# Attention scores as three products in 64-row tiles, in batches of three node groups

## The chip, the cores and the metric

The kernel runs on one core of a Trainium2 chip. The metric is the device time of one execution in microseconds (us). Engines are named as the profile names them: PE is TensorE (PEld its weight loads), ACT is ScalarE, DVE is VectorE, POOL is GpSimd, SP is the queue that starts the loads. PSUM is the memory that PE writes; it has 8 banks of 128 x 512 fp32.

## The reference, cut to what matters

Input is x (3072 nodes x 128 features) and a 3072 x 3072 adjacency matrix. After a first graph step come two attention blocks, then cosine similarities with a top 3, then two Chebyshev layers with layer norms. The change lies in the attention blocks, which are

```python
for b in range(BLOCKS):            # 2
    q = split_heads(x @ wq[b].T)   # 2 heads of 64 features
    k = split_heads(x @ wk[b].T)
    v = split_heads(x @ wv[b].T)
    score = jnp.tanh(jnp.einsum('hnd,hmd->hnm', q, k))
    att = jnp.einsum('hnm,hmd->hnd', score, v)
    att = att.transpose(1, 0, 2).reshape(N, H)
    x = x + jax.nn.relu(att @ ffn_w[b].T + ffn_b[b])
```

## The kernel before

It is one program with five engine queues written out by hand; each queue runs in order, and semaphores alone tie them together. The stages are: the front (first graph step, with keys and values of block 0 made on the side), the attention section (two blocks), the cosine and top 3 stage, and four passes over the adjacency matrix.

**The attention section.** A block runs over 6 tiles of 512 query nodes (`TW`), and each tile over 24 groups of 128 key nodes (`BLOCKS`). For one group PE makes the scores of both heads, each 128 key nodes x 512 queries in a PSUM bank of its own (`score`, lines 791 and 792); ACT takes the tanh of both banks in one instruction (`tanh_tile`, line 513) into `probs` in SBUF; PE then weighs the values with them (`weigh`, line 798), adding up in bank 6, head 0 in partitions 0 to 63 and head 1 in 64 to 127. Three pairs of banks (`SLOTS`) hold scores, so `score` of group g waits for the tanh of group g-3 (`tanh_done`), and `weigh` of g waits for the tanh of g.

**Precision.** A query or key q is split in a high part and a low part, both of type fp32r; scores are sums of products of the parts. Before the change `k_split[b][h]` holds, for one head, the high part of the keys in partitions 0 to 63 and the low part in 64 to 127, and `q_hi[h]` and `q_lo[h]` hold the same 64 features twice, in both halves. One product over 128 rows with `q_hi` gives high x high + low x high, the second with `q_lo` gives high x low + low x low. `weigh` is a plain fp32 matmul, which the hardware takes as two instructions; so each `weigh` call is four PE instructions for its two heads, and each side product below is two or, in four pieces, eight.

**Order on PE.** Two groups of scores ahead: scores of g+2 and g+3, then weighing of g and g+1. At the end of a tile weighing 20 to 23 comes in one row of four, and the next tile begins with four groups of scores before its first weighing. Between the batches stand side products into bank 7: `feed` (line 807), `keys` (827), `values` (832), `queries` (839), the transposes `y_to_rows` and `unit_to_columns` (707), and in the first tile of block 0 `last_gate`, `last_f1` and `last_h2`. There are 49 of these in the section, four in most tiles. Each stands between a weighing and the scores after it. Tiles 1 to 4 of a block are one hardware loop (`Fori`).

**Splitting on ACT and DVE.** `q_hi_of` on ACT makes four copies of 64 x 512 for a query tile, `q_lo_of` on DVE four subtractions; `k_hi_of` and `k_lo_of` make two each. They go through the helpers `copy` (line 417) and `sub` (line 1038). In the front, `kv0_of` on ACT and `k0_lo_of` on DVE do this for the keys of block 0, once for each of 5 tiles; the first query tile (line 839) is made at the end of the front, and the first score waits for its four subtractions. The front's own work is `high_part` on ACT (`hi_front`, line 417), `low_part` on DVE (`lo_front`, line 1038), products on PE (690 to 692), and once in a tile the sum `sum_stage` on DVE (line 1066), for which PE waits at line 741.

Of the kernel before, what the change touches and what calls it, by code (L numbers as in the profile page):

```python
# [23 lines left out]
P = 128  # L24
# [8 lines left out]
N = 3072  # L33
TW = 512
# [11 lines left out]
SLOTS = 3  # L46
BANKS = 8
# [17 lines left out]
def gnn_kernel(nc, x_rows_d, x_cols_d, adj_t, w_h, w_hf, wq, wk, wv, ffn_w, ffn_b, cheb_w, cheb_b, out):  # L65
    with ExitStack() as ctx:
# [54 lines left out]
        def at(name, kb, width, dt=F32):  # L121
# [3 lines left out]
        k_split = [[at(f"k_split{b}{h}", 36 * b + 12 * h, N, F32R) for h in range(HEADS)] for b in range(LAYERS)]  # L125
# [8 lines left out]
        q_hi = [at(f"q_hi{h}", 72 + 24 * h, N, F32R) for h in range(HEADS)]  # L134
        q_lo = [at(f"q_lo{h}", 84 + 24 * h, N, F32R) for h in range(HEADS)]
        probs_all = at("probs", 128, SLOTS * HEADS * TW)
        probs = [probs_all[:, s * HEADS * TW:(s + 1) * HEADS * TW] for s in range(SLOTS)]

# [64 lines left out]
            tanh_done: SLOTS, probs_used: SLOTS, cos_kept: BANKS, index_done: 2, exp_done: 2,  # L203
# [211 lines left out]
        def _(act):  # L415
# [91 lines left out]
            def tanh_tile(b, t, after):  # L507
                for g in range(BLOCKS):
# [4 lines left out]
                    act.activation(probs[s], ps[:, HEADS * s * TW:HEADS * (s + 1) * TW], ACT.Tanh).then_inc(  # L513
# [3 lines left out]
            for b in range(LAYERS):  # L517
# [3 lines left out]
                def first(g):  # L521
                    f = last_tile[b]
                    if b == 0 and g == 4:
                        last_gate_of(f)
                    if b == 0 and g == 13:
# [3 lines left out]
                    if b == 1 and g == 9:  # L529
                        k_hi_of(1, TILES - 1, f + 1)  # L530
                    if g == 19:
# [4 lines left out]
                def tile_t(t):  # L536
                    f = job_f(b, t - 1)

                    def later(g):
                        if g == 5:  # L540
                            relu_of(b, t - 1, f)
                        if b == 0 and g == 9:
                            k_hi_of(1, t - 1, f + 1)
                        if b == 1 and g == 15:
                            unit_hi_of(t - 1, f + 2)
                        if g == 19 and not isinstance(t, int):
                            q_hi_of(t + 1, f + 3)
                        if g == 19 and isinstance(t, int) and b == 0:
# [131 lines left out]
        def _(pe):  # L680
# [57 lines left out]
            def gate_of(tau):  # L738
# [5 lines left out]
                pe.wait_ge(k0_lo, 2 * tau + CREDIT)  # L744
# [716 lines left out]
```

## Time and profile before

| | |
|---|---|
| median of 3 runs | 1437.3 us (1435.91 to 1438.19) |
| span of the profiled execution | 1435.7 us; no time of its own is listed beside the span, so the span stands for it |
| PE busy | 1334.4 us, 93% |
| ACT / DVE / POOL busy | 903.8 us, 63% / 780.8 us, 54% / 194.4 us, 14% |
| attention section (first to last score and weighing) | about 177.6 to 777 us of the span |

The profiled execution's span lies 1.6 us under the median and 0.2 us under the fastest of the three runs. To read it: busy shares are means over stages with different limits; in the slices of the page a digit is tenths of a slice of 35.9 us. PEclk is the granted clock of TensorE, of which 1.00 is 2.4 GHz and 0.50 is 1.2 GHz. Matmuls are pipelined: a record lasts longer than the distance to the next start, so distances between starts, or the pieces of the chain of waits, tell what one costs.

### The profile page before, as it was taken

Reading aid. Unit: us, or ns where it says so; the run is one execution under the profiler, and the core shown is the slowest. Engines: PE = TensorE matmul, PEld = TensorE weight load, DVE = VectorE, ACT = ScalarE, POOL = GpSimd, SP = SyncE. Lnnn points to the kernel's source line nnn. Section 1 sums busy time; section 2 is a strip of 40 time slices with the busy share of each in tenths; the row PEclk is TensorE's granted clock in tenths of the full one; section 3 lists DMA queues with packets and bytes.
Section 4 is the critical chain, followed back from the end, with each engine's and each line's share of the span. In section 5 each row is a group of like instructions: output and inputs, shape, how many; then the busy total and the mean of one; then the engine's idle time right before and its main releaser. Section 6 shows DMA issues by size and latency. Waiting matters only on the chain.

```text
span 1435.7 us, 17993 instructions
## 1 busy us (share of the span) xinstructions
PE 1334.4 (93%) x5520; PEld 865.8 (60%) x5520; DVE 780.8 (54%) x885; ACT 903.8 (63%) x1080; POOL 194.4 (14%) x251
## 2 busy tenths in 40 slices
PE   8999899999999999999998877667999999999994
PEld 7677654545445455545554655433788778888773
DVE  5777611101111111111111999897888889888994
ACT  3676555555555555555554988762777777777672
POOL 0400000000000000000000358883000000000332
PEclk9999999999999999999999989988999999999997
DMA  7688300000000100000000510015998989999992
GB/s 269 220 280 278 128 0 1 0 0 0 0 0 0 45 0 8 8 0 7 7 8 0 206 27 24 26 53 180 338 327 304 315 308 315 344 334 320 309 318 84
DMA packets 57748, 193.62 MB, mean 135 GB/s; under 512 B 7344, under 2 KB 11184, under 8 KB 57392
## 3 DMA queue, kind: packets, MB, share of 16 engines
q1 hardware_dynamic: 53632, 184.24, 36.8%
q0 software_dynamic: 2784, 6.30, 1.5%
q10 hardware_dynamic: 1296, 2.62, 0.5%
q8 instruction: 19, 0.31, 0.1%
q14 instruction: 17, 0.14, 0.0%
HBM read 189.99 MB, written 3.15 MB: 135 GB/s over the span
## 4 chain that ended last, share of the span: by engine, by line
PE 79%; DVE 8%; POOL 7%; issue 3%; DMA 1%; ACT 1%; SPq 0%; ACTq 0%; DVEq 0%; POOLq 0%
PE ps L798 19%; PE ps L791 11%; PE ps L690 10%; PE ps L692 10%; PE ps L691 10%; PE ps L792 9%; DVE top_i L1289 3%; DVE top_v L1287 3%; POOL gather L369 3%; POOL plane_x L389 1%; PE ps L707 1%; POOL exp_stage L384 1%; PE ps L839 1%; PE ps L807 1%; PE ps L725 1%
## 5 line engine op out<-in xcount | busy, mean ns | idle before, releaser
L513 ACT ACTIVATE probs<-ps 128x1024 f32<-128x1024 f32 x288 | 291.5, 1024 | 266.4 <-PE ps L792 150.4
L417 ACT ACTIVATE hi_cheb<-raw_cheb 128x1024 fp32r<-128x1024 f32 x253 | 266.1, 1059 | 100.5 <-PE ps L692 68.5
L1038 DVE TENSOR_TENSOR lo_cheb<-raw_cheb,hi_cheb 128x1024 fp32r<-128x1024 f32 x253 | 307.5, 1240 | 39.9 <-ACT hi_cheb L417 34.6
L798 PE MATMUL ps<-probs,v_rows 128*64 128x512 f32 x1152 | 276.3, 604 | 0.0
L791 PE MATMUL ps<-q_hi,k_split 128*128 (+1 forms) x576 | 251.0, 436 | 4.2 <-DVE q_lo L1038 4.2
L792 PE MATMUL ps<-q_lo,k_split 128*128 (+1 forms) x576 | 227.8, 395 | 0.0
L791 PEld LDWEIGHTS ps<-q_hi,k_split 128*128 128x128 f32 x576 | 109.1, 189 | 98.8 <-issue 57.8
L798 PEld LDWEIGHTS ps<-probs,v_rows 128*64 128x64 f32 x1152 | 70.9, 136 | 136.5 <-issue 98.0
L792 PEld LDWEIGHTS ps<-q_lo,k_split 128*128 128x128 f32 x576 | 109.4, 190 | 27.3 <-issue 7.7
L690 PE MATMUL ps<-hi_cheb,a_hi 128*128 128x512 f32 x288 | 118.3, 411 | 0.0
L1038 DVE TENSOR_TENSOR q_lo<-ps,q_hi 64x512 f32 (+1 forms) x48 | 33.0, 688 | 148.8 <-ACT q_hi L417 148.3
L323 POOL TENSOR_TENSOR inv_norm<-squares,half_power 128x4 f32 (+1 forms) x7 | 10.2, 1462 | 763.4 <-DVE squares L1153 728.0
L692 PE MATMUL ps<-hi_cheb,a_lo 128*128 128x512 f32 x288 | 112.7, 391 | 0.0
L691 PE MATMUL ps<-lo_cheb,a_hi 128*128 128x512 f32 x288 | 112.4, 390 | 0.0
L940 PE MATMUL ps<-unit_hi,block_split 128*128 128x512 f32 x144 | 67.4, 468 | 46.8 <-ACT cos_rows L417 44.2
L690 PE MATMUL ps<-hi_cheb,z_hi 128*128 128x512 f32 x264 | 104.9, 397 | 1.2 <-DVE lo_cheb L1038 1.2
L1038 DVE TENSOR_TENSOR lo_front<-raw_front,hi_front 128x1024 fp32r<-128x1024 f32 x72 | 88.4, 1264 | 30.2 <-ACT hi_front L417 30.2
L692 PE MATMUL ps<-hi_cheb,z_lo 128*128 128x512 f32 x264 | 103.0, 390 | 0.0
L691 PE MATMUL ps<-lo_cheb,z_hi 128*128 128x512 f32 x264 | 102.9, 390 | 0.0
L417 ACT ACTIVATE hi_front<-raw_front 128x1024 fp32r<-128x1024 f32 x72 | 74.5, 1056 | 39.1 <-PE ps L692 35.7
L417 ACT ACTIVATE cos_rows<-ps 128x512 f32<-128x512 f32 x144 | 74.0, 633 | 22.1 <-DVE top_i L1289 9.7
L1287 DVE MAX8 top_v<-cos_rows 128x8 f32<-128x3072 f32 x24 | 80.4, 3350 | 1.8 <-ACT cos_rows L417 1.7
(157 smaller groups left out, 1796.2 us busy)
## 6 DMA issues: line engine op xcount, KB each, us to landing
raw_cheb<-in_adj_t SPq DMA_DIRECT2D x264, 512.0 KB, 5.2
raw_front<-in_adj_t SPq DMA_DIRECT2D x72, 512.0 KB, 4.8
adj_kept<-in_adj_t SPq DMA_DIRECT2D x6, 512.0 KB, 9.3
plane_x<-in_x_cols SPq DMA_DIRECT2D x6, 256.0 KB, 5.1
xh<-in_x_rows SPq DMA_DIRECT2D x1, 1536.0 KB, 10.5
plane_x<-in_x_rows ACTq DMA_DIRECT2D x1, 1536.0 KB, 6.6
y_scratch<-y_rows SPq DMA_DIRECT2D x6, 256.0 KB, 2.3
out_rows<-out_stage POOLq DMA_DIRECT2D x6, 256.0 KB, 4.7
```

The costliest lines, as they stand in the source:

```text
L369: pool.indirect_dma_start(gather[:, (j % GATHERS) * TOP + k, :], None, y_dram[:, :], bass.IndirectOffsetOnAxis(ap=top_i[:, j * 8 + k:j * 8 ...
L417: return act.activation(dst, src, ACT.Copy)
L513: act.activation(probs[s], ps[:, HEADS * s * TW:HEADS * (s + 1) * TW], ACT.Tanh).then_inc(tanh_done, 1)
L690: pe.matmul(dst, zh[:, zj], hi[:, part], start=(j == 0), stop=False)
L691: pe.matmul(dst, zh[:, zj], lo[:, part], start=False, stop=False)
L692: mm = pe.matmul(dst, zl[:, zj], hi[:, part], start=False, stop=(j == BLOCKS - 1))
L791: pe.matmul(dst, kb, q_hi[h][:, tile(t)], start=True, stop=False)
L792: mm = pe.matmul(dst, kb, q_lo[h][:, tile(t)], start=False, stop=True)
L798: mm = pe.matmul(bank(6)[h * DH:(h + 1) * DH, :], v_rows[b][:, g * P + h * DH:g * P + (h + 1) * DH], probs[g % SLOTS][:, h * TW:(h + 1) * TW],
L940: pe.matmul(dst, hi, unit_hi[:, nodes], start=True, stop=False)
L1038: return dve.tensor_tensor(out=dst, in0=a, in1=b.bitcast(F32), op=ALU.subtract)
L1287: dve.max(top, cos_rows[j % 2][:, :]).then_inc(top_done, 1)
```

## The change

Each head's scores become three products (high x high, high x low, low x high; low x low is dropped). Both heads' parts now lie in one tensor, head 0 in partitions 0 to 63 and head 1 in 64 to 127, so each product has 64 rows, and the two heads' products, which stand next to each other, use different halves of the array's rows and different banks. PE alternates between three groups of scores and three of weighing, with scores one batch ahead. `probs` gets six buffers in place of three; PSUM keeps its three slots. The splits become one instruction of 128 x 512 each. The tile loop on PE is written out rather than a hardware loop (ACT and DVE keep theirs). Side products move to the new batches.

```diff
--- before.py
+++ after.py
@@ -44,6 +44,8 @@
 DH = P // HEADS
 LAYERS = 2
 SLOTS = 3
+PROBS = 2 * SLOTS
+BATCHES = BLOCKS // SLOTS
 BANKS = 8
 TOP = 3
 GATHERS = 10
@@ -122,7 +124,8 @@
             return nc.alloc_sbuf_tensor_at(name, [P, width], dt, offset=base + kb * KB)
-        k_split = [[at(f"k_split{b}{h}", 36 * b + 12 * h, N, F32R) for h in range(HEADS)] for b in range(LAYERS)]
+        k_hi = [at(f"k_hi{b}", 36 * b, N, F32R) for b in range(LAYERS)]
+        k_lo = [at(f"k_lo{b}", 36 * b + 12, N, F32R) for b in range(LAYERS)]
         v_rows = [at(f"v_rows{b}", 36 * b + 24, N) for b in range(LAYERS)]
         xh = cols(at("xh", 36, 2 * N)[:, :], 2 * P)
@@ -131,10 +134,9 @@
         lo_front = [at(f"lo_front{i}", 100 + 4 * i, CW, F32R) for i in range(SPLITS)]
         h0_hi, h0_lo = at("h0_hi", 116, N, F32R), at("h0_lo", 128, N, F32R)
-        q_hi = [at(f"q_hi{h}", 72 + 24 * h, N, F32R) for h in range(HEADS)]
-        q_lo = [at(f"q_lo{h}", 84 + 24 * h, N, F32R) for h in range(HEADS)]
-        probs_all = at("probs", 128, SLOTS * HEADS * TW)
-        probs = [probs_all[:, s * HEADS * TW:(s + 1) * HEADS * TW] for s in range(SLOTS)]
+        q_hi, q_lo = at("q_hi", 72, N, F32R), at("q_lo", 84, N, F32R)
+        probs_all = at("probs", 96, PROBS * HEADS * TW)
+        probs = [probs_all[:, s * HEADS * TW:(s + 1) * HEADS * TW] for s in range(PROBS)]
         y_rows = at("y_rows", 0, N)
@@ -456,8 +458,7 @@
             def kv0_of(tau):
                 act.wait_ge(kv_ready, 2 * tau + CREDIT + 1)
-                for h in range(HEADS):
-                    copy(k_split[0][h][0:DH, tile(tau)], bank(7)[h * DH:(h + 1) * DH, :]).then_inc(k0_hi, 1)
+                copy(k_hi[0][:, tile(tau)], bank(7)).then_inc(k0_hi, 1)
                 act.wait_ge(kv_ready, 2 * tau + CREDIT + 2)
                 copy(v_rows[0][:, tile(tau)], ps[:, tile(tau)]).then_inc(v0_kept, 1)
@@ -494,15 +495,11 @@
             def k_hi_of(b, tau, job):
                 act.wait_ge(side_ready, job + 1)
-                for h in range(HEADS):
-                    copy(k_split[b][h][0:DH, tile(tau)], bank(7)[h * DH:(h + 1) * DH, :]).then_inc(k_hi_kept, 1)
+                copy(k_hi[b][:, tile(tau)], bank(7)).then_inc(k_hi_kept, 1)
             def q_hi_of(t, job):
                 act.wait_ge(side_ready, job + 1)
-                for h in range(HEADS):
-                    for z in range(2):
-                        copy(q_hi[h][z * DH:(z + 1) * DH, tile(t)],
-                             bank(7)[h * DH:(h + 1) * DH, :]).then_inc(q_hi_kept, 1)
+                copy(q_hi[:, tile(t)], bank(7)).then_inc(q_hi_kept, 1)
             def tanh_tile(b, t, after):
                 for g in range(BLOCKS):
@@ -510,7 +507,7 @@
                     act.wait_ge(scores_ready, BLOCKS * (TILES * b + t) + g + 1)
                     act.wait_ge(probs_used, BLOCKS * (TILES * b + t) + g + 1)
-                    act.activation(probs[s], ps[:, HEADS * s * TW:HEADS * (s + 1) * TW], ACT.Tanh).then_inc(
+                    act.activation(probs[g % PROBS], ps[:, HEADS * s * TW:HEADS * (s + 1) * TW], ACT.Tanh).then_inc(
                         tanh_done, 1)
                     after(g)
@@ -785,11 +782,12 @@
             def score(b, t, g):
                 pe.wait_ge(tanh_done, BLOCKS * (TILES * b + t) + g + 1)
-                for h in range(HEADS):
-                    dst = bank(HEADS * (g % SLOTS) + h)
-                    kb = k_split[b][h][:, g * P:(g + 1) * P]
-                    pe.matmul(dst, kb, q_hi[h][:, tile(t)], start=True, stop=False)
-                    mm = pe.matmul(dst, kb, q_lo[h][:, tile(t)], start=False, stop=True)
+                terms = ((k_hi[b], q_hi), (k_hi[b], q_lo), (k_lo[b], q_hi))
+                for i, (k, q) in enumerate(terms):
+                    for h in range(HEADS):
+                        half = slice(h * DH, (h + 1) * DH)
+                        mm = pe.matmul(bank(HEADS * (g % SLOTS) + h), k[half, g * P:(g + 1) * P],
+                                       q[half, t * TW:(t + 1) * TW], start=(i == 0), stop=(i == len(terms) - 1))
                 mm.then_inc(scores_ready, 1)
             def weigh(b, t, g):
@@ -797,7 +795,7 @@
                 for h in range(HEADS):
                     mm = pe.matmul(bank(6)[h * DH:(h + 1) * DH, :],
                                    v_rows[b][:, g * P + h * DH:g * P + (h + 1) * DH],
-                                   probs[g % SLOTS][:, h * TW:(h + 1) * TW],
+                                   probs[g % PROBS][:, h * TW:(h + 1) * TW],
                                    start=(g == 0), stop=(g == BLOCKS - 1))
                 mm.then_inc(probs_used, 1)
@@ -850,83 +848,83 @@
...
-                score(b, 0, 0)
-                score(b, 0, 1)
-                for g in range(0, BLOCKS, 2):
-                    f = last_tile[b]
+                def score_batch(t, k):
+                    for g in range(k * SLOTS, (k + 1) * SLOTS):
+                        score(b, t, g)
+                def weigh_batch(t, k):
+                    for g in range(k * SLOTS, (k + 1) * SLOTS):
+                        weigh(b, t, g)
+                score_batch(0, 0)
...
                 def tile_t(t):
                     f = job_f(b, t - 1)
                     pe.wait_ge(side_done, f)
-                    score(b, t, 0)
-                    score(b, t, 1)
-                    for g in range(0, BLOCKS, 2):
-                        if g == 2:
+                    score_batch(t, 0)
+                    for k in range(BATCHES):
+                        if k == 1:
                             feed(b, t - 1, f)
-                        if g == 6 and b == 0:
+                        if k + 1 < BATCHES:
+                            score_batch(t, k + 1)
+                        if k == 0:
+                            pe.wait_ge(att_kept, CREDIT + TILES * b + t)
+                        if k == 2 and b == 0:
                             keys(1, f + 1)
-                        if g == 6 and b == 1:
+                        if k == 2 and b == 1:
                             y_to_rows(f + 1)
-                        if g == 10 and b == 0:
+                        if k == 3 and b == 0:
                             values(1, f + 2)
-                        if g == 12 and b == 1:
+                        if k == 4 and b == 1:
                             unit_to_columns(t - 1, f + 2)
-                        if g == 16 and not isinstance(t, int):
+                        if k == 5 and t < TILES - 1:
                             queries(b, t + 1, f + 3)
-                        if g == 16 and isinstance(t, int) and b == 0:
+                        if k == 5 and t == TILES - 1 and b == 0:
                             queries(1, 0, first_q[1])
-                        if g + 2 < BLOCKS:
-                            score(b, t, g + 2)
-                            score(b, t, g + 3)
-                        if g == 0:
-                            pe.wait_ge(att_kept, CREDIT + TILES * b + t)
-                        weigh(b, t, g)
-                        weigh(b, t, g + 1)
-                with pe.Fori(1, TILES - 1) as t:
+                        weigh_batch(t, k)
+                for t in range(1, TILES):
                     tile_t(t)
-                tile_t(TILES - 1)
             def cosines(q, i, tiles):
@@ -1119,11 +1115,8 @@
             def k_lo_of(b, tau, n):
-                for h in range(HEADS):
-                    dve.wait_ge(k_hi_kept, 2 * n + h + 1)
-                    k = k_split[b][h]
-                    ins = sub(k[DH:P, tile(tau)], bank(7)[h * DH:(h + 1) * DH, :], k[0:DH, tile(tau)])
-                ins.then_inc(side_done, 1)
+                dve.wait_ge(k_hi_kept, n + 1)
+                sub(k_lo[b][:, tile(tau)], bank(7), k_hi[b][:, tile(tau)]).then_inc(side_done, 1)
             def v_of(b, tau, job):
                 dve.wait_ge(side_ready, job + 1)
@@ -1131,13 +1124,8 @@
             def q_lo_of(t, n):
-                for h in range(HEADS):
-                    dve.wait_ge(q_hi_kept, 4 * n + 2 * h + 2)
-                    for z in range(2):
-                        part = slice(z * DH, (z + 1) * DH)
-                        ins = sub(q_lo[h][part, tile(t)], bank(7)[h * DH:(h + 1) * DH, :], q_hi[h][part, tile(t)])
-                ins.then_inc(side_done, 1)
+                dve.wait_ge(q_hi_kept, n + 1)
+                sub(q_lo[:, tile(t)], bank(7), q_hi[:, tile(t)]).then_inc(side_done, 1)
             def rows_of(tau, job):
```

The instruction order on PE, early in the first tile of block 0. Before: scores of two groups, four weighing matmuls (two groups x two heads), a side product (line 818, `last_f1`), and scores again. Names end in a buffer number: `q_hi_72` and `q_lo_74` are head 0, `q_hi_73` and `q_lo_75` head 1.

```order
L791 MATMUL ps<-q_hi_72,k_split_49 128x512
L792 MATMUL ps<-q_lo_74,k_split_49 128x512
L791 MATMUL ps<-q_hi_73,k_split_50 128x512
L792 MATMUL ps<-q_lo_75,k_split_50 128x512
L798 MATMUL ps<-probs,v_rows_53 64x512 x4
L818 MATMUL ps<-sum_stage,whf_s 128x512
L791 MATMUL ps<-q_hi_72,k_split_49 128x512
L792 MATMUL ps<-q_lo_74,k_split_49 128x512
L791 MATMUL ps<-q_hi_73,k_split_50 128x512
L792 MATMUL ps<-q_lo_75,k_split_50 128x512
```

After the change, at the same place, three groups of scores (a row with x2 is head 0 and head 1), a side product (line 820, `last_h2`), and six weighing matmuls (three groups x two heads):

```order
L789 MATMUL ps<-q_hi,k_hi_49 128x512 x2
L789 MATMUL ps<-q_lo,k_hi_49 128x512 x2
L789 MATMUL ps<-q_hi,k_lo_51 128x512 x2
L789 MATMUL ps<-q_hi,k_hi_49 128x512 x2
L789 MATMUL ps<-q_lo,k_hi_49 128x512 x2
L789 MATMUL ps<-q_hi,k_lo_51 128x512 x2
L789 MATMUL ps<-q_hi,k_hi_49 128x512 x2
L789 MATMUL ps<-q_lo,k_hi_49 128x512 x2
L789 MATMUL ps<-q_hi,k_lo_51 128x512 x2
L820 MATMUL ps<-plane_x,wh_s 128x512
L796 MATMUL ps<-probs,v_rows_53 64x512 x6
```

A group of scores went from four matmuls over 128 rows to six over 64 rows, and a batch from two groups to three. A side product stood between a weighing and the scores after it; now most stand between scores and the weighing after them. At the start of a tile nothing stands between its first two batches of scores, so six groups of scores run in a row there (eighteen such x2 rows), where four did.

On ACT, where the front ends and the section begins, the loop's last key copies and the first query copies before:

```order
L417 ACTIVATE k_split_50<-ps 64x512
L461 REGISTER_ALU
L417 REGISTER_ALU
L417 ACTIVATE v_rows_53<-ps 128x512
L471 REGISTER_ALU
L471 COMPARE_AND_BRANCH
L417 ACTIVATE q_hi_72<-ps 64x512 x2
L417 ACTIVATE q_hi_73<-ps 64x512 x2
```

and after:

```order
L419 ACTIVATE k_hi_49<-ps 128x512
L462 REGISTER_ALU
L419 REGISTER_ALU
L419 ACTIVATE v_rows_53<-ps 128x512
L472 REGISTER_ALU
L472 COMPARE_AND_BRANCH
L419 ACTIVATE q_hi<-ps 128x512
```

Two key copies became one and four query copies one; the subtractions on DVE go the same way.

## Rows read from the trace of the kernel before

**Rows 1.** The page, part 1: busy us, share, instructions
```profile
PE 1334.4 (93%) x5520; PEld 865.8 (60%) x5520; DVE 780.8 (54%) x885; ACT 903.8 (63%) x1080; POOL 194.4 (14%) x251
```

**Rows 2.** Engines by stretch: length, then busy us (records) of each, PEclk, DMA, GB/s
```profile
171.50:176.50 5.00, 1.13 (x2) 0.30 (x2) 2.45 (x4) 2.36 (x4) 0.00 (x0) 1.00 0.01 3
176.50:183.40 6.90, 5.84 (x14) 4.58 (x15) 0.99 (x2) 2.37 (x3) 0.00 (x0) 0.51 0.00 0
...
190.00:777.00 587.00, 587.00 (x2428) 293.73 (x2426) 82.50 (x126) 327.94 (x358) 5.04 (x5) 1.00 0.01 5
```

**Rows 3.** Groups in 184 to 777 us: busy, mean ns, idle before, releasers
```profile
L513 ACT ACTIVATE probs<-ps 128x1024 f32<-128x1024 f32 x286 | 289.5, 1024 | 261.9 <-PE ps L792 145.9 <-PE ps L798 115.5
```

**Rows 4.** The chain of waits over one tile: start us, us, what
```profile
279.40 3.58 PE ps L798 x16
282.98 0.43 PE ps L791
283.41 0.23 PE ps L792
...
286.61 0.23 PE ps L792
286.84 1.87 PE ps L798 x8
288.70 1.06 PE ps L807 x2
...
329.44 3.58 PE ps L798 x16
```

**Rows 5.** PE and ACT in order, start of a tile: start us, us, engine
```profile
282.91 0.50 PE L791 MATMUL ps<-q_hi,k_split 128*128 x1
283.02 0.19 PEld L792 LDWEIGHTS ps<-q_lo,k_split 128*128 128x128 f32 x1
...
283.25 0.39 PE L792 MATMUL ps<-q_lo,k_split 128*128 x1
283.25 0.19 PEld L791 LDWEIGHTS ps<-q_hi,k_split 128*128 128x128 f32 x1
...
283.71 0.40 PE L792 MATMUL ps<-q_lo,k_split 128*128 x1
...
284.14 2.86 ACT L513 ACTIVATE probs<-ps 128x1024 f32<-128x1024 f32 x3 [2.61 <-PE ps L792]
...
286.45 0.39 PE L792 MATMUL ps<-q_lo,k_split 128*128 x1
```

**Rows 6.** The first weighing of a batch: its two heads, their loads
```profile
500.10 0.39 PE L792 MATMUL ps<-q_lo,k_split 128*128 128x512 f32 x1
500.42 0.65 PE L798 MATMUL ps<-probs,v_rows 128*64 128x512 f32 x2
...
500.42 0.20 PEld L798 LDWEIGHTS ps<-probs,v_rows 128*64 128x64 f32 x4 [0.36 <-issue]
```

**Rows 7.** The chain of waits: `values`, eight instructions with 128 columns each
```profile
506.26 1.09 PE ps L832 x8
```

**Rows 8.** In order: from the first queries to the first score
```profile
173.40 2.44 ACT L417 ACTIVATE q_hi<-ps 64x512 fp32r<-64x512 f32 x4 [5.05 <-PE ps L839]
174.71 2.79 DVE L1038 TENSOR_TENSOR q_lo<-ps,q_hi 64x512 fp32r<-64x512 f32 x4 [2.52 <-ACT q_hi L417]
...
177.56 0.79 PE L791 MATMUL ps<-q_hi,k_split 128*128 128x512 f32 x1 [4.19 <-DVE q_lo L1038]
```

**Rows 9.** The front, one tile's end in order; then waits, 40 to 189 us
```profile
98.75 1.21 ACT L417 ACTIVATE k_split<-ps 64x512 f32 x2 [1.13 <-PE ps L754]
99.49 1.41 DVE L1038 TENSOR_TENSOR k_split<-ps,k_split 64x512 f32 x2 [0.61 <-ACT k_split L417]
...
100.47 2.94 ACT L417 ACTIVATE hi_front<-raw_front 128x1024 fp32r<-128x1024 f32 x3
...
PE ps L741 <- DVE sum_stage L1066: 4.0, 5, 1.0
```

More of the change, by code:

```diff
@@ L522, in first @@
                     f = last_tile[b]
-                    if b == 0 and g == 4:
+                    if b == 0 and g == 5:
                         last_gate_of(f)
-                    if b == 0 and g == 13:
+                    if b == 0 and g == 14:
                         k_hi_of(0, TILES - 1, f + 3)
@@ L528, in first @@
                         relu_of(0, TILES - 1, f)
-                    if b == 1 and g == 9:
+                    if b == 1 and g == 11:
                         k_hi_of(1, TILES - 1, f + 1)
-                    if g == 19:
+                    if g == 20:
                         q_hi_of(1, second_q[b])
@@ L541, in later @@
                             relu_of(b, t - 1, f)
-                        if b == 0 and g == 9:
+                        if b == 0 and g == 11:
                             k_hi_of(1, t - 1, f + 1)
-                        if b == 1 and g == 15:
+                        if b == 1 and g == 17:
                             unit_hi_of(t - 1, f + 2)
-                        if g == 19 and not isinstance(t, int):
+                        if g == 20 and not isinstance(t, int):
                             q_hi_of(t + 1, f + 3)
-                        if g == 19 and isinstance(t, int) and b == 0:
+                        if g == 20 and isinstance(t, int) and b == 0:
                             q_hi_of(0, first_q[1])
@@ L852, in _ @@
             pe.wait_ge(agg_kept, TILES)
-            pe.wait_ge(k0_lo, 2 * (TILES - 1) + CREDIT)
+            pe.wait_ge(k0_lo, TILES - 1 + CREDIT)
             pe.wait_ge(v0_kept, TILES - 1)
@@ L866, in _ @@
+                f = last_tile[b]
+                for k in range(BATCHES):
                     if b == 0:
-                        if g == 2:
+                        if k == 1:
                             last_gate(f)
-                        if g == 6:
+                        if k == 2:
                             last_f1(f + 1)
-                        if g == 8:
+                    else:
+                        if k == 1:
+                            feed(0, TILES - 1, f)
+                    if k == 4 and b == 1:
+                        values(1, f + 2)
+                    if k == 5:
+                        pe.wait_ge(side_done, second_q[b])
+                    if k + 1 < BATCHES:
+                        score_batch(0, k + 1)
+                    if k == 0:
+                        pe.wait_ge(att_kept, CREDIT + TILES * b)
+                    if b == 0:
+                        if k == 2:
@@ L872, in _ @@
                             last_h2(f + 2)
-                        if g == 10:
+                        if k == 3:
                             keys(0, f + 3)
-                        if g == 14:
+                        if k == 4:
                             values(0, f + 4)
                     else:
-                        if g == 2:
-                            feed(0, TILES - 1, f)
-                        if g == 6:
+                        if k == 2:
                             keys(1, f + 1)
-                        if g == 10:
-                            values(1, f + 2)
@@ L884, in _ @@
[L884 removed]
+                    if k == 5:
                         queries(b, 1, second_q[b])
[L886 to L895 removed]
+                    weigh_batch(0, k)
@@ L1085, in k0_lo_of @@
             def k0_lo_of(tau):
-                for h in range(HEADS):
-                    dve.wait_ge(k0_hi, 2 * tau + h + 1)
-                    k = k_split[0][h]
-                    sub(k[DH:P, tile(tau)], bank(7)[h * DH:(h + 1) * DH, :], k[0:DH, tile(tau)]).then_inc(k0_lo, 1)
+                dve.wait_ge(k0_hi, tau + 1)
+                sub(k_lo[0][:, tile(tau)], bank(7), k_hi[0][:, tile(tau)]).then_inc(k0_lo, 1)
             for c in range(SPLITS, CHUNKS):
```

23 lines of the change are left out of this document (8 added, 15 removed).

## The prediction

> **What bounds the kernel now.** The page first: PE is busy 93% of the span [rows 1]. The change lies in the attention section, so next the busy times by stretch: from 190 to 777 us PE is busy for all of the 587.0 us, at a granted clock of 1.00, while ACT is busy 327.9 us and DVE 82.5 us [rows 2]. PE's own work sets this section, and 288 tanh instructions of 1.02 us wait mostly for PE [rows 3]. The chain of waits says what each piece of PE's work costs. One tile lasts 329.44 - 279.40 = 50.04 us. In it a score matmul costs (286.61 - 283.41) / 14 = 0.229 us, a group four of them. Eight weighing instructions (two groups) take 1.87 us and sixteen 3.58, so four more groups' worth of pairs cost (3.58 - 1.87) / 4 = 0.43 us a pair, and each batch has 1.87 - 4 x 0.43 = 0.15 us on top. The first score matmul after a weighing takes 0.43 in place of 0.23: 0.20 us on top [rows 4]. A side product is 1.06 us, of which the same 0.20 is the entry after weighing: 0.86 net; `values` is 1.09, net 0.89 [rows 4, 7]. The sum of a tile: 96 x 0.229 = 22.0, 48 x 0.43 = 20.6, 11 batches x 0.35 = 3.9, four side products 3.5, together 50.0, as measured. So nothing waits, and the tile is a count of starts.
>
> **Can two 64-row products run at once?** This decides everything. The trace has no 64-row product. The nearest row is weighing, whose heads use two 64-column halves: its first two records, 0.64 us each, lie together within 0.65 us, and four weight loads within 0.20 us [rows 6]. The two heads there run side by side, and one call for two heads costs two passes, not four. I take it that row halves do the same: the two heads read different partitions and write different banks. A pair then costs what one 128-row product costs now, 0.23 us. Bounds: 0.215 (a weighing pair is 0.43 for an instruction of two passes of 512 columns) and, if the two weight loads go one behind the other, about 0.24 (loads start 0.11 apart when nothing holds them, 282.91 and 283.02 [rows 5], twice that is 0.22, with 0.02 of handover). If they do not run at once, a pair costs 0.46.
>
> A load need not wait for the product before it: a score's load starts at 283.25, in the same 10 ns as the product before it on the same rows [rows 5]. The Trainium skill (TensorE: Matmul & The Clock Gate, Part 3, The mechanism) says that a weight load overlaps a running matmul only when the row group differs. By this trace that does not hold for full-height products, and by that rule each pair would wait for its load, which is the rival "loads in the open" below.
>
> **The change part by part**, against the span of 1435.7 us.
> 1. Scores: 288 groups x one start fewer x 0.23 = -66.2 us. (Four matmuls become three pairs.)
> 2. Batches: a tile had 11 score and 11 weighing batches, it has 7 and 7 (eight of each, but the first two of scores and the last two of weighing run together). 4 x 0.35 x 12 tiles = -16.8 us, if a change between 64-row and 64-column tiles costs what one between 128 x 128 and 64-column does.
> 3. Side products: the array was in the right shape for the scores behind them. Now they have another shape than both neighbours, so each gets a second entry. 49 x 0.20 = +9.8 us. Bounds 0 and 0.35 each (0 to 17). PE waits about 0.32 us from the last score's start to the first weighing load (500.10 to 500.42), against 0.23 in a stream [rows 6]: the array empties first. The Trainium skill (TensorEngine Tiling (Array Packing), Key Properties) states that changing the mode drains the engine, which agrees.
> 4. Start of a tile: six groups of scores run in a row through three PSUM slots. A group now takes 3 x 0.23 = 0.69 us, but tanh follows tanh at (2.86 - 1.02) / 2 = 0.92 us, and starts 0.43 after the last product of its group starts (283.71 to 284.14) [rows 5]. With the first product at 0: tanh 0 runs 0.90 to 1.92, tanh 1 1.82 to 2.84, tanh 2 2.74 to 3.76. Group 3 may start at 2.07. Group 4, due 2.76, waits for tanh 1 and its own load (0.11): about 3.0. Group 5 waits for tanh 2: 3.9 in place of 3.45. So 0.5 us for each of 12 tiles: +6.0 us (0 to 10). Elsewhere a batch of three groups needs 2.8 us of ACT in a period of about 5.0 (9 x 0.23 + 6 x 0.43 + 0.35): hidden, with room for the 0.6 us copies.
> 5. First queries: four copies and four subtractions stand between 173.40 and the first score at 177.56, 4.16 us [rows 8]. One copy (0.60), one subtraction (0.70) and 0.15 of handover make 1.45: -2.7 us. Behind this gap PE runs 6.9 us at 0.51 of its clock [rows 2]; its 14 products cost 0.43 each, and at full clock 0.23. With the gap cut to 1.5 us I expect the clock to stay: -2.8 us (0 if not). In later tiles these splits lie beside PE's work and cost nothing before or after.
> 6. Front: one key copy in place of two on ACT (1.21 us for two) and one subtraction in place of two on DVE (1.41) let the next `hi_front` start 0.6 us sooner. PE waited for the sum behind this chain five times, 4.0 us in all, and four of these follow a key copy [rows 9]. 4 x 0.6 = -2.4 us (0 to -4.0).
> 7. The written-out loop: the chain shows no piece at a tile's start beyond the 0.20 of any batch, so nothing to gain. PE must take its instructions twice as fast, two products in 0.23 us; `values` already runs eight in 0.89 [rows 7], so that is at the edge of what is shown, and free. Six `probs` buffers cost nothing; weighing a batch later is what they are for.
>
> Sum: -66.2 - 16.8 + 9.8 + 6.0 - 2.7 - 2.8 - 2.4 = -75.1. The span becomes 1360.6, and the median, 1.6 above the span before, 1362.
>
> The later stages are as before but shifted in time, the cosine stage with its changing clock among them; I allow 4 us either way.
>
> **The rivals.**
> - *One after the other (slower).* The row halves do not overlap. Place: every score group; price 0.23 x (6 - 4) = 0.46 us each, +132.5; term 4 disappears (a group of 1.4 us is slower than tanh). 1437.3 + 132.5 - 16.8 + 9.8 - 7.9 = 1555. For it: no row shows a row half. Against it: the column halves [rows 6]. The kernel becomes slower as soon as a pair costs more than 0.23 + 75.1 / 864 = 0.317 us. Chance 0.09.
> - *Loads in the open (slower too).* The halves overlap, but a pair's loads wait for the pair before, as they do after a weighing, where the first score record is 0.50 long against 0.39, 0.11 more [rows 5]. A pair is 0.34, +95 against the forecast: 1457. Against it: the load at 283.25. Chance 0.04.
> - *Shape changes dear.* Row halves to column halves costs 0.2 more each way: 14 changes x 12 x 0.2 = +33.6: 1396. If part of it, 1375 to 1396. Chance 0.08.
> - *The pairs change nothing in time*, through a mixture near the point of 0.317: chance 0.01.
> - *Forecast*: 1345 to 1378, with the bounds of a pair (-13 and +9), of the side products (-10 and +7), of terms 5 and 6 (+5) and of the later stages. Chance 0.78.
>
> **How the numbers follow.** A measurement of this kernel tells about 0.2% (3 us) from no change. Faster: 0.78 + 0.08 = 0.86. Same: 0.01. Slower: 0.09 + 0.04 = 0.13. The range takes in the forecast's own and most of the dear shape changes, 1344 to 1390, which leaves out a little under 0.2.
>
> **What would show it.** In the changed profile: pairs of score records starting within about 10 ns, pairs 0.23 apart (term 1); the first record after each weighing batch about 0.2 late, and again before and after side products (2, 3); one wait for the tanh of up to 0.5 us in the fifth and sixth group of a tile, and none elsewhere (4); the first score about 1.5 us after the queries' product and no cold stretch behind it (5); shorter waits of line 741's successor for the sum (6); a tile of about 44 us in place of 50. Score starts 0.23 apart one by one would mean the first rival, and pairs 0.34 apart the second. The prediction is wrong if the row halves don't overlap; if it is right on that, it can be off by some ten us through the price of a change of shape.

## The result, and the profile after

The changed kernel takes 1362.8 us (median of 4 runs, 1362.3 to 1364.2) against 1437.7 before: ratio 0.949, 95% interval 0.9475 to 0.9505, 74.9 us less. Forecast were 1362 and 75.1 less. The profiled execution took 1364.2 us, with a span of 1362.5.

Busy times by stretch, from the page's part 1 and the busy times by stretch (length, then PE, PEld, DVE, ACT, POOL, the granted clock, DMA share, GB/s):

```profile
PE 1263.4 (93%) x6096; PEld 813.5 (60%) x6096; DVE 746.5 (55%) x837; ACT 860.1 (63%) x1032; POOL 193.7 (14%) x251
174.00:178.50 4.50, 3.15 (x16) 2.52 (x18) 0.69 (x1) 1.71 (x3) 0.00 (x0) 0.62 0.00 0
178.50:190.00 11.50, 11.50 (x68) 5.60 (x66) 0.00 (x0) 7.96 (x9) 0.00 (x0) 1.00 0.00 0
190.00:700.00 510.00, 510.00 (x2938) 240.18 (x2936) 55.02 (x86) 281.00 (x311) 5.04 (x5) 1.00 0.02 6
```

PE is still busy all through the attention section, at full clock. It has more records than before (6096 against 5520) in less time; the rows below show products running side by side. The section, from the first score's start to the last weighing's start, fell from 599.6 to 530.1 us.

The chain of waits over one tile (start us, us, what), to be laid beside [rows 4]:

```profile
223.85 4.82 PE ps L789 x36
228.67 2.73 PE ps L796 x12
231.39 1.06 PE ps L805 x2
232.45 2.26 PE ps L789 x18
234.71 2.73 PE ps L796 x12
237.44 2.28 PE ps L789 x18
239.72 1.05 PE ps L825 x2
240.77 2.73 PE ps L796 x12
...
262.94 5.30 PE ps L796 x24
268.24 4.82 PE ps L789 x36
```

The tile is 268.24 - 223.85 = 44.39 us in place of 50.04. Eighteen products over 64 rows take 2.26 to 2.30 us: nine times 0.23 and one entry of 0.20. Side products cost 1.05 us between scores and weighing, and where one stands between weighing and scores (line 805) the scores behind it still take 2.26: both sides pay an entry now.

PE and ACT in order inside one batch (start us, us, engine; x2 is the two heads):

```profile
243.43 0.50 PE L789 MATMUL ps<-q_hi,k_hi 64*128 64x512 f32 x2
243.53 0.19 PEld L789 LDWEIGHTS ps<-q_lo,k_hi 64*128 64x128 f32 x2
...
243.76 0.40 PE L789 MATMUL ps<-q_lo,k_hi 64*128 64x512 f32 x2
243.77 0.19 PEld L789 LDWEIGHTS ps<-q_hi,k_lo 64*128 64x128 f32 x2
...
244.00 0.40 PE L789 MATMUL ps<-q_hi,k_lo 64*128 64x512 f32 x2
```

Two records of 0.4 us lie within 0.40 us, and the next two start 0.23 to 0.24 later (0.33 behind the batch's first pair, which holds part of the entry). Their two loads fit in 0.19 us, so the loads are side by side too, as the column halves' loads in [rows 6] were.

A tile's fourth, fifth and sixth group, in order:

```profile
225.98 0.40 PE L789 MATMUL ps<-q_hi,k_hi 64*128 64x512 f32 x2
...
226.79 0.19 PEld L789 LDWEIGHTS ps<-q_hi,k_hi 64*128 64x128 f32 x2 [0.38 <-ACT probs L510]
226.79 0.50 PE L789 MATMUL ps<-q_hi,k_hi 64*128 64x512 f32 x2
...
227.70 0.19 PEld L789 LDWEIGHTS ps<-q_hi,k_hi 64*128 64x128 f32 x2 [0.39 <-ACT probs L510]
```

The fifth and sixth groups wait for tanh (ACT, line 510), as forecast. The whole row of 36 takes 4.82 us, where two batches without the wait and with one entry would take 2.27 + 2.07 = 4.34: 0.48 us.

The end of the front, in order, beside [rows 8], and the waits for the sum, beside [rows 9]:

```profile
172.75 1.12 PE L837 MATMUL ps<-plane_y,wq_s 128*128 128x512 f32 x2 [0.85 <-DVE sum_stage L1064]
173.91 0.60 ACT L419 ACTIVATE q_hi<-ps 128x512 fp32r<-128x512 f32 x1 [5.39 <-PE ps L837]
174.61 0.69 DVE L1036 TENSOR_TENSOR q_lo<-ps,q_hi 128x512 fp32r<-128x512 f32 x1 [1.92 <-ACT q_hi L419]
...
175.35 0.80 PE L789 MATMUL ps<-q_hi,k_hi 64*128 64x512 f32 x2 [1.48 <-DVE q_lo L1036]
...
PE ps L738 <- DVE sum_stage L1064: 2.6, 5, 1.0
```

The first score starts 1.44 us after the first copy in place of 4.16. The five waits fell from 4.0 to 2.6 us.

### The profile page after: what moved, and what is told of

Read it like the earlier page. It is cut to its first block, busy times and chain, and to the rows that moved or that the text cites. A ratio compares the mean times of both kernels' runs of the same rounds, so it can differ in the third digit from the quotient of the medians.

```text
span 1362.5 us, 18659 instructions
## 1 busy us (share of the span) xinstructions
PE 1263.4 (93%) x6096; PEld 813.5 (60%) x6096; DVE 746.5 (55%) x837; ACT 860.1 (63%) x1032; POOL 193.7 (14%) x251
## 4 chain that ended last, share of the span: by engine, by line
PE 79%; DVE 8%; POOL 7%; issue 2%; DMA 2%; ACT 1%; SPq 0%; DVEq 0%; POOLq 0%; ACTq 0%
PE ps L796 19%; PE ps L789 16%; PE ps L687 11%; PE ps L689 11%; PE ps L688 11%; DVE top_i L1277 3%; DVE top_v L1275 3%; POOL gather L371 3%; POOL plane_x L391 1%; PE ps L704 1%; POOL exp_stage L386 1%; PE ps L837 1%; PE ps L805 1%; DMA raw_cheb<-in_adj_t 1%; PE ps L722 1%
## 5 line engine op out<-in xcount | busy, mean ns | idle before, releaser
L510 ACT ACTIVATE probs<-ps 128x1024 f32<-128x1024 f32 x288 | 273.0, 1029 | 209.4 <-PE ps L789 209.4
L796 PE MATMUL ps<-probs,v_rows 128*64 128x512 f32 x1152 | 265.7, 600 | 0.0
L796 PEld LDWEIGHTS ps<-probs,v_rows 128*64 128x64 f32 x1152 | 75.2, 136 | 150.9 <-issue 118.3
L789 PE MATMUL ps<-q_hi,k_hi 64*128 64x512 f32 x576 | 125.5, 432 | 1.5 <-DVE q_lo L1036 1.5
L789 PE MATMUL ps<-q_lo,k_hi 64*128 64x512 f32 x576 | 113.8, 392 | 0.0
L789 PE MATMUL ps<-q_hi,k_lo 64*128 64x512 f32 x576 | 113.4, 390 | 0.0
L789 PEld LDWEIGHTS ps<-q_hi,k_hi 64*128 64x128 f32 x576 | 54.3, 185 | 86.5 <-issue 65.8
L419 ACT ACTIVATE hi_front<-raw_front 128x1024 fp32r<-128x1024 f32 x72 | 75.1, 1057 | 40.5 <-PE ps L689 36.9
L1277 DVE FIND_INDEX8 top_i<-top_v,cos_rows 128x8 uint32<-128x3072 f32 x24 | 80.5, 3352 | 0.0
```

The lines of the kernel that those rows point to most:

```text
L419: return act.activation(dst, src, ACT.Copy)
L510: act.activation(probs[g % PROBS], ps[:, HEADS * s * TW:HEADS * (s + 1) * TW], ACT.Tanh).then_inc(tanh_done, 1)
L789: mm = pe.matmul(bank(HEADS * (g % SLOTS) + h), k[half, g * P:(g + 1) * P], q[half, t * TW:(t + 1) * TW], start=(i == 0), stop=(i == len(t ...
L796: mm = pe.matmul(bank(6)[h * DH:(h + 1) * DH, :], v_rows[b][:, g * P + h * DH:g * P + (h + 1) * DH], probs[g % PROBS][:, h * TW:(h + 1) * TW],
L1277: dve.max_index(top_i[:, j * 8:(j + 1) * 8], top, cos_rows[j % 2][:, :]).then_inc(index_done, 1)
```

## The experiments

Two theories stood against each other: that the gain comes from pairs of products sharing the time of one (with small terms for entries and waits), and that larger batches, the fewer instructions of the splits, the buffers or the written-out loop carry it. All times are medians; the kernel before was run beside each (1435.8 to 1437.7 us), and the ratio is to it.

**1. Pairs without the larger batches.** PE's order of before with the new products:

```diff
-                    for k in range(BATCHES):
+                    for g in range(0, BLOCKS, 2):
...
-                            score_batch(t, k + 1)
+                            score(b, t, g + 2)
+                            score(b, t, g + 3)
...
-                        weigh_batch(t, k)
+                        weigh(b, t, g)
+                        weigh(b, t, g + 1)
```

> The changed kernel with its three products in 64-row tiles, but PE's order of before: two groups of scores, two of weighing (eleven and eleven batches in a tile). My theory: four more pairs of batches in a tile, 4 x 0.35 x 12 = +16.8 us, and no wait at a tile's start, since only four groups of scores run in a row there, -5.9: 1362.8 + 10.9 = 1374 us. Rival (the larger batches carry most of the gain): 1400 us or more.

Measured: 1383.3 us, ratio 0.963 (0.9617 to 0.9649). That is 9 us over the 1374 expected. The section is 549.6 us, 19.5 more than in the changed kernel, where I expected 10.9. In tiles of block 0 the chain shows a wait ahead of `values` that my theory had not foreseen:

```profile
240.66 0.91 PE ps L789 x6
...
243.42 0.61 ACT k_hi L419
...
244.16 0.70 DVE k_lo L1035
...
244.91 1.16 PE ps L830 x8
```

`values` waits for the keys' subtraction, this for ACT's copy, and the copy stood behind the twelfth tanh, where the order by threes has it; with batches of two that is too late. A second run moved it back:

```diff
-                        if b == 0 and g == 11:
+                        if b == 0 and g == 9:
                             k_hi_of(1, t - 1, f + 1)
```

> The two-by-two order again, with ACT's copy of the keys moved back to where it stood before the change, behind the tenth tanh of a tile in place of the twelfth (in the first tile behind the fourteenth, or tenth). The first two-by-two run lay 9 us above what the batch entries explain, and its trace showed waits of 0.87 us ahead of values. If the place of that copy made them: 8.4 us less than 1383, 1374 to 1375 us. If the batches cost more than I worked out: 1383.

Measured: 1380.7 us, ratio 0.960 (0.9583 to 0.9618). The expected 8.4 us did not come back: the median fell by 2.6 us and the section by 3.5, to 546.1. In the tiles of block 0 the wait is gone, and a tile takes 45.4 us in place of 46.3. Against the changed kernel's 44.4 that is 1.0 more, where the theory has 1.4 - 0.5 = 0.9. The first tile of this profile had a cold stretch that the first run's did not have, which hides a part of the gain. In four tiles of block 1 the same kind of wait is left. There `queries` waits for the subtraction `unit_lo`, this for ACT's copy `unit_hi`, and that copy still stands behind the eighteenth tanh, where the kernel before has it behind the sixteenth:

```profile
571.10 0.91 PE ps L789 x6
...
573.86 0.61 ACT unit_hi L419
...
574.59 0.70 DVE unit_lo L1035
...
575.34 1.12 PE ps L837 x2
```

These four tiles are 1.9 us over the changed kernel's (45.3 against 43.4), and the last tile, which has no such copy, 1.0 (43.4 against 42.3): about 0.9 us each, 3.4 us in all. Without them the section is 12.6 us over the changed kernel's, against 10.9 expected. That moving the copy `unit_hi` as well would take the 3.4 us back was not run. Either way 54 to 57 of the 75 us are left without the larger batches (some 6 of them from the shorter splits, terms 5 and 6), and the rival is wrong.

**2. Larger batches without the pairs.** The kernel before, with batches of three and its 128-row products (ACT's copies between the tanh instructions stand where the changed kernel has them):

```diff
+BATCHES = BLOCKS // SLOTS
...
-                    for g in range(0, BLOCKS, 2):
+                    for k in range(BATCHES):
```

> The kernel of before with its 128-row score products and three probs buffers, but PE alternates between three groups of scores and three of weighing. My theory: -16.8 us of entries; side products keep the scores' shape and cost no second entry; a group of four products (0.92 us) is as long as the distance of two tanh, so no wait at a tile's start: 1437.7 - 16.8 = 1421 us. Rival (batches carry most): 1395 or less. Rival (three probs buffers hold the batches up): no gain, 1437.

Measured: 1424.5 us, ratio 0.991 (0.9884 to 0.9931), 3.5 us over the 1421 expected. The section is 586.0 us, 13.6 less than before, against 16.8 expected. The price of an entry is right all the same. From the last weighing of one tile to that of the next, a tile of block 1 takes 570.75 - 523.00 = 47.75 us, and 578.71 - 529.63 = 49.08 us before, 1.33 less (1.40 expected). The chains of waits, this run first, then before:

```profile
523.00 5.30 PE ps L799 x24
...
570.75 5.30 PE ps L799 x24
```

```profile
529.63 3.58 PE ps L798 x16
...
578.71 3.58 PE ps L798 x16
```

A tile of block 0 falls only from 50.05 to 49.2 us, since `values` there waits for the keys' subtraction, as in experiment 1. The run also prices the side products. Here they have the shape of the scores that they follow, and two instructions cost 0.86 us between scores and weighing, where they cost 1.05 in the changed kernel:

```profile
271.13 0.86 PE ps L840 x2
```

**3. A fourth pair.** Low x low put back:

```diff
-                terms = ((k_hi[b], q_hi), (k_hi[b], q_lo), (k_lo[b], q_hi))
+                terms = ((k_hi[b], q_hi), (k_hi[b], q_lo), (k_lo[b], q_hi), (k_lo[b], q_lo))
```

> The changed kernel with the fourth product, low x low, put back as a fourth pair, which computes again what the kernel before did. My theory: a pair costs what one 128-row product costs, 288 x 0.23 = +66.2 us, and the wait at a tile's start goes, -5.9: 1423 us, 0.23 us a pair. Rival (a pair of 64-row products is dearer than 0.23 by itself and something else pays for it): more than 1435.

Measured: 1423.2 us, ratio 0.991 (0.9892 to 0.9934). The section grew by 590.4 - 530.1 = 60.3 us; with the 12 waits of 0.48 gone, a pair costs (60.3 + 5.8) / 288 = 0.230 us. Splitting the array gives nothing by itself: four pairs cost what four whole products cost. The gain is the product left out, which the 128-row form could not leave out, since it carried two of the four at once.

**4. Do the heads have to be neighbours?**

```diff
-                for i, (k, q) in enumerate(terms):
-                    for h in range(HEADS):
+                for h in range(HEADS):
+                    for i, (k, q) in enumerate(terms):
```

> The changed kernel, but each group's six products in the order of head 0 three times, then head 1 three times. My theory (two products run at once only when neighbours use different row halves): a batch of eighteen products has five such neighbours in place of nine, thirteen slots of 0.23 us in place of nine, 4 x 0.23 x 96 = +88 us, and the wait at a tile's start goes (a group is then slower than tanh), -5.9: 1445 us. Rival (the halves run fully free of each other, order does not matter): 1363. Rival (different products never overlap, only the same product of two heads): eighteen slots, +199, 1556.

Measured: 1366.2 us, ratio 0.951 (0.9493 to 0.9525). My theory missed by 79 us; the section is 529.9 us, against 530.1 in the changed kernel. Its first tile had no cold stretch (PE at half clock), which is worth 1.0 us; a tile takes 44.46 us against 44.39, so the order costs less than 0.1 us a tile. PE in order, at the start of a batch, where the program has head 0's three products and then head 1's:

```profile
244.40 0.50 PE L789 MATMUL ps<-q_hi,k_hi 64*128 64x512 f32 x2
...
244.74 0.40 PE L789 MATMUL ps<-q_lo,k_hi 64*128 64x512 f32 x2
...
244.97 0.40 PE L789 MATMUL ps<-q_hi,k_lo 64*128 64x512 f32 x2
```

Both heads' `q_hi,k_hi` start together, though two products stand between them in the program. Each half of the rows takes its own next product. How far ahead it can be taken, a batch with nine of one head and then nine of the other tells:

```diff
+                    for h in range(HEADS):
                         for g in range(k * SLOTS, (k + 1) * SLOTS):
-                            score(b, t, g)
+                            score(b, t, g, h)
```

(Not shown: head 0's products now carry each group's wait for a tanh, and head 1's the signal that its scores are ready.)

> The changed kernel with a batch's nine products of head 0 first and its nine of head 1 behind them. The run with three and three showed no loss, so the halves do not need neighbours. If PE takes for each row half the next product of its own from far ahead in its queue: no loss in a batch, 1363 to 1370 us. If it looks ahead by only a few products, head 1 starts late: with a reach of three products, six of nine slots are not shared, +6 x 0.23 x 96 = +132, 1495; with a reach of six, +3 x 0.23 x 96 = +66, 1429.

Measured: 1492.6 us, ratio 1.038 (1.0359 to 1.0407), near the time forecast for a reach of three. PE in order, in a batch that waits for no tanh (its first product starts at 248.03):

```profile
249.06 0.39 PE L790 MATMUL ps<-q_lo,k_hi 64*128 64x512 f32 x1
249.29 0.39 PE L790 MATMUL ps<-q_hi,k_lo 64*128 64x512 f32 x1
249.30 0.61 PE L790 MATMUL ps<-q_hi,k_hi 64*128 64x512 f32 x2
249.64 0.50 PE L790 MATMUL ps<-q_lo,k_hi 64*128 64x512 f32 x2
249.88 0.48 PE L790 MATMUL ps<-q_hi,k_lo 64*128 64x512 f32 x2
```

Head 0's sixth product starts at 249.29, and head 1's first, the tenth in the program, at 249.30. Head 0's seventh follows at about 249.52, so the two in the row at 249.30 are 0.22 apart. Then the halves go on side by side, each at its own pace, about 0.1 us out of step, and head 1's last six run alone. So it is in 85 of the 96 batches. In the other eleven, the second batches at a tile's start, head 0's seventh waits for a tanh, and head 1's first starts with it. In all 96, head 1's first load starts within about 10 ns of the load of head 0's seventh product, which is three ahead in the program. That load is also the last of the batch that has to wait for a tanh, fulfilled long before or not, and this run does not tell whether the number of products or the place of that wait sets the reach.

The section is 659.8 us, 129.7 more than in the changed kernel. A tile takes 10.4 us more (54.83 against 44.39), 125 in twelve; the other 4 us are a longer cold stretch behind the first queries (13.7 us in place of 3.4). A batch takes 3.56 us in place of 2.28, 1.28 more where 1.38 was forecast.

**5. The small parts.** The changed kernel again, as a neighbour, and three edits:

> The changed kernel once more, unaltered, as the neighbour of the three below, whose effects are a few us: 1363 us.

Measured: 1363.1 us, ratio 0.949 (0.9481 to 0.9508), span of the profiled execution 1361.1.

```diff
-PROBS = 2 * SLOTS
+PROBS = SLOTS
```

> The changed kernel with three probs buffers in place of six. My theory: tanh then starts behind the weighing that frees its buffer, 0.43 us a group, and three of them (0.92 apart) end about 3.6 us after a weighing batch begins; the third group of the next scores, the only one that needs the third tanh, comes at 4.1. Nothing waits: 1363 to 1364 us. Rival (the six buffers are what lets batches of three run): a wait of 0.5 us or more in each of 96 batches, +48 us or more.

Measured: 1368.2 us, ratio 0.952 (0.951 to 0.9536), 5.1 over its neighbour, so my expectation of no wait missed. The section grew by 3.4 us. It is not a wait in each batch but about 0.4 us in a tile. In block 0 the chain of waits has it ahead of `values`:

```profile
240.46 1.89 PE ps L796 x8
...
244.31 0.63 ACT k_hi L419
...
245.06 0.70 DVE k_lo L1036
...
245.81 1.16 PE ps L830 x8
```

The tanh instructions run later, the key copy behind them too, and `values` waits for it, as in experiment 1. In block 1 the same chain runs through `unit_hi` and `unit_lo` to `queries` (43.8 us a tile against 43.4). Six buffers are worth a few us here; batches of three don't need them.

```diff
-                        if k == 1:
+                        if k == 0:
                             feed(b, t - 1, f)
```

> The changed kernel with the side product feed moved, in ten tiles, from ahead of the third batch of scores to between the first two. My theory: the six groups of scores in a row no longer outrun tanh, which takes back 0.49 us, and one more entry of 0.20 us comes in: 10 x -0.29 = -2.9 us, 1360 us. Rival (the 0.49 us at a tile's start is not a wait for tanh but for something else, such as the copy of bank 6): no gain, or feed waits there for that copy, 1363 to 1370.

Measured: 1361.0 us, ratio 0.948 (0.9466 to 0.9494), 2.1 under its neighbour. The chain at a tile's start has no wait left:

```profile
265.87 2.30 PE ps L789 x18
268.17 1.06 PE ps L805 x2
269.22 2.27 PE ps L789 x18
```

The section is 527.5 us, 2.5 less than in the neighbour's profile (530.0), where 2.9 was expected. The intervals of the two ratios overlap, so by the medians alone this is not told apart from the changed kernel; by the trace it is the faster section, and it has the lowest median of all kernels run.

```diff
-                with pe.Fori(1, TILES - 1) as t:
-                    tile_t(t)
-                tile_t(TILES - 1)
+                for t in range(1, TILES):
+                    tile_t(t)
```

> The kernel of before with PE's tile loop of the attention section written out, nothing else. My theory: nothing, 1437 us within 2. Rival (part of the gain came from the loop): 1432 or less.

Measured: 1437.8 us, ratio 1.0008 (0.9999 to 1.0017). The loop has no part in the gain. (The reverse, the new products inside a hardware loop, was not tried.)

**6. The splits in halves.** Two instructions of 64 rows for each split:

```diff
-                copy(q_hi[:, tile(t)], bank(7)).then_inc(q_hi_kept, 1)
+                for h in range(HEADS):
+                    half = slice(h * DH, (h + 1) * DH)
+                    ins = copy(q_hi[half, tile(t)], bank(7)[half, :])
+                ins.then_inc(q_hi_kept, 1)
```

> The changed kernel with every split of queries and keys done in two instructions of 64 rows (on ACT and on DVE), where it has one of 128 rows; before the change there were two for keys and four for queries. My theory: from the queries' product to the first score 0.6 + 0.7 = 1.3 us more than 2.6, 3.9 us; in the front the waits for the sum go back from 0.4 to 0.75 us each, 4 x 0.35 = +1.4; nothing in the rest of the section: 1363 + 2.7 = 1366 us, or 1368 if the cold stretch behind the gap doubles. Rival (the splits are hidden everywhere, and the earlier start came from elsewhere): 1363.

Measured: 1366.8 us, ratio 0.951 (0.9487 to 0.9524). In order, and the waits for the sum:

```profile
172.31 1.12 PE L846 MATMUL ps<-plane_y,wq_s 128*128 128x512 f32 x2 [0.85 <-DVE sum_stage L1073]
...
176.22 0.80 PE L798 MATMUL ps<-q_hi,k_hi 64*128 64x512 f32 x2 [2.78 <-DVE q_lo L1045]
...
PE ps L747 <- DVE sum_stage L1073: 3.9, 5, 1.0
```

From the queries' product to the first score it takes 3.91 us (2.60 in the changed kernel), and the waits are 3.9 us again (2.6). Both small terms come from the splits, at the size measured; in the section nothing else moved (531.0 us, of which the longer cold stretch is 0.9).

## Why the prediction came out as it did, step by step

- **What bounds the kernel.** Shown: PE was and is busy through the section, and most edits moved the time by PE's starts. The rest came by waits for a copy that stood too late on ACT (experiments 1, 2 and the three buffers), a kind of wait that the prediction did not price.
- **Two 64-row products at once.** Right, and it decided the case: two records within 0.40 us, pairs 0.23 apart, 0.230 us for a fourth pair. The low and high bounds (0.215 and 0.24) were not needed. The reason given ("the two heads read different partitions and write different banks") fits; that they must stand next to each other, which I took for granted in naming them neighbours and wrote down as theory for experiment 4, is not needed. The rival "loads in the open" fell with the row of two loads inside 0.19 us. In the row at 243.77 the loads start with products that run on the same rows (243.76). By the Trainium skill (TensorE: Matmul & The Clock Gate, Part 3, The mechanism) a weight load overlaps a running matmul only when the row group differs; this row differs from it.
- **Term 1, scores, -66.2.** The fourth pair measured 66.1.
- **Term 2, batches, -16.8.** In tiles without a wait experiment 2 measured 1.33 to 1.36 us of the 1.40 a tile, about 16 in twelve; its section fell by 13.6, as waits ahead of `values` took the rest. That the entry between row halves and column halves costs what it did before was right: a batch is 9 x 0.23 + 0.2, weighing 2.73 for three groups, as 6 x 0.43 + 0.15 says.
- **Term 3, side products, +9.8.** Right in the rows: 1.05 to 1.06 us on the way from scores to weighing, and a full entry in the scores behind line 805. In experiment 2, where the side product has the scores' shape, it costs 0.86 us at the same place: the second entry is 0.19. The terms add up to the tile: 72 pairs 16.56, weighing 20.64, seven changes of batch 2.45, four side products 3.47 and their second entries 0.80, the wait 0.48, together 44.40 against 44.39 measured.
- **Term 4, a tile's start, +6.0.** 12 x 0.48 = 5.8, and ACT is what PE waits for; in experiment 5 the run with `feed` between the batches took it back.
- **Term 5, first queries.** -2.7 was exact (5.32 to 2.60 us). The clock part missed: I expected the clock to stay at 2.4 GHz after a gap of 1.5 us, for -2.8. In the changed kernel's profile the clock still fell, to 1.2 GHz, but for 3.4 us in place of 6.8; the first 36 products took 5.87 us against 4.82 in the later tiles, 1.05 more, where before the cold stretch cost 2.7. So about -1.7. Behind the same gap of 2.61 us between the two starts it did not fall at all in three other runs' profiles, and fell for 13.7 us in one. With a gap of this length it can go either way.
- **Term 6, front, -2.4.** Too large: -1.4. Each of the four waits fell from 0.75 to 0.4 us, not by the 0.6 that ACT gained. Experiment 6 brought them back, so the place was right and the size off.
- **The sum.** The profiles differ by 73.2 us: 69.5 in the section, 2.2 ahead of it and 1.5 behind it. Ahead of it the changed kernel's profile lost 1.9 us at 43 to 49 us of the span, where the first scaling on POOL took 2.13 us in place of 1.05 and a cold stretch followed; its second profile has 1.05 there, no cold stretch, and its first score 4.0 us sooner than before (173.6 against 177.6), as terms 5 and 6 without the clock make it (2.7 + 1.4). That is not the change. The agreement of the total to 0.2 us is luck in part: terms 5 and 6 gave 2 us less, the stages behind gave 1.5 that no term had.
- **Term 7, at nothing.** The loop: right (experiment 5). Six `probs` buffers cost nothing, but they are not what lets batches of three run: with three the kernel is 5 us slower, not 48.
- **The other rivals.** One after the other (1555), and dear changes of shape (1396), did not come; nor was any sign of them in a row.

## What to carry to other kernels

Where a product over 128 rows is two products over 64 stacked, ask whether one of the stacked ones can be dropped: as pairs on the two halves of the rows they cost the same start for start, and each pair left out saves a whole one (0.23 us at 512 columns of fp32r). When one engine is busy throughout and never waits, price its starts from the chain of waits and recount them in the new order; entries on a change of shape (0.20 and 0.15 us here) and the places where the faster engine now overtakes its feeder are the terms that a plain count of products leaves out. A copy's place behind a fixed tanh is tuned to the batch size: change one, and check every such copy (here the keys' and `unit_hi`, about 0.9 us a tile each).

## What the runs showed of the hardware that I had not expected

- The two halves of TensorE's rows take products out of program order with respect to each other. With three products of one half ahead of the other's, the pairs still start together (a tile of 44.46 us in place of 44.39). With nine ahead, the tenth in the program starts with the sixth, before the seventh to ninth, and five to six of nine products on each half run alone (54.83 us). The Trainium skill (TensorE: Matmul & The Clock Gate, Part 3, The mechanism) says that matmuls start and end strictly in program order. For products on different row halves this case's traces show otherwise: in the rows at 244.40 of experiment 4 the fourth product starts with the first.
- The clock after a short gap is not the same in every execution. In nine profiles the first score starts 2.60 to 2.61 us after the queries' product. Behind it the clock fell to 1.2 GHz for 3.4 us in five of them (the changed kernel twice, four products, `feed` between, two by two with early keys), for 13.7 us in one (nine apart), and not at all in three (two by two, heads apart, three buffers). With halved splits, 3.91 us, it fell for 6.8 us. With 5.32 to 5.33 us it fell for 6.8 us in two profiles (before, three batches only) and for 3.4 in one (before, written out).
